# Convolution phase: a batch's multiplications and additions in frames of their own, and its tap mean on ScalarE

## The diff under test

In every batch but the last, the eight multiplications by `gain` stand in frames 2 to 9 of the next batch, now in place in `total`, and the eight additions to `mid` in frames 10 to 17; the store follows at frame 20 in place of 12. ScalarE's wait before it writes a `total` buffer anew is on the additions. For the windows 2 to 207 the mean of the taps' products is made by ScalarE, between its bends and a square, in place of VectorE. Four setup operations (`size`, `shift`) stand before and beside the layout of the taps.

```diff
--- before.py
+++ after.py
@@ -1412,7 +1412,7 @@
         rstd = sb("rstd", [P, 2, BANKS])
         bent = sb("bent", [P, 2, 2, C])
         total = sb("total", [P, 2, NT, C])
-        scaled = sb("scaled", [P, 2, C])
+        scaled = sb("scaled", [P, C])
         mid = sb("mid", [P, NT, C])
         bank = psum("bank", [P, 2, BANKS, C])
 
@@ -1491,7 +1491,7 @@
                     for g in range(2):
                         sp.wait_ge(conv_done, NT * v + BANKS * g + BANKS)
                         load_window(row_of_frame(v + 2), v % 2, g)
-                if f == NT + 4 and b > 0:
+                if f == 2 * NT + 4 and b > 0:
                     sp.wait_ge(finished, NT * b)
                     sp.dma_start(out[b * N - N:b * N, :].rearrange("(t p) c -> p t c", p=P), mid[:]
                                  ).then_inc(stored, 16)
@@ -1536,15 +1536,15 @@
                     pool.wait_ge(pool_added, adds_until(v - 1) - 4 + POOL_AT[g, j])
                 pool.tensor_tensor(row, row, bent[:, g, j - 1, :], ALU.add).then_inc(pool_added, 1)
 
-            def finish(b, t):
+            def scale(b, t):
                 pool.wait_ge(dve_added, adds_until(b * TO + TO - 1))
                 pool.wait_ge(pool_added, adds_until(b * TO + TO - 1))
-                if NT * b + t > 1:
-                    pool.wait_ge(finished, NT * b + t - 1)
-                pool.tensor_tensor(scaled[:, t % 2, :], total[:, b % 2, t, :], gain[:], ALU.mult).then_inc(gained, 1)
+                pool.tensor_tensor(total[:, b % 2, t, :], total[:, b % 2, t, :], gain[:], ALU.mult).then_inc(gained, 1)
+
+            def add_to_rows(b, t):
                 pool.wait_ge(gained, NT * b + t + 1)
                 pool.wait_ge(mid_loaded, 16 * b + 16)
-                pool.tensor_tensor(mid[:, t, :], mid[:, t, :], scaled[:, t % 2, :], ALU.add).then_inc(finished, 1)
+                pool.tensor_tensor(mid[:, t, :], mid[:, t, :], total[:, b % 2, t, :], ALU.add).then_inc(finished, 1)
 
             for w in range(2):
                 for c in range(2):
@@ -1559,7 +1559,9 @@
                     low(v + 2, v % 2, 1)
                 add(v, 1, 1)
                 if v >= TO and 2 <= v % TO < 2 + NT:
-                    finish(v // TO - 1, v % TO - 2)
+                    scale(v // TO - 1, v % TO - 2)
+                if v >= TO and 2 + NT <= v % TO < 2 + 2 * NT:
+                    add_to_rows(v // TO - 1, v % TO - 2 - NT)
 
         @block.scalar
         def _(act):
@@ -1584,6 +1586,12 @@
             def std_high_part(v, g):
                 act.wait_ge(std_turned, 2 * v + g + 1)
                 act.activation(high[:, g, :], bank[:, 1 - g, SPARE, 0:P], ACT.Copy).then_inc(std_high, 1)
+
+            def mean(w):
+
+                act.wait_ge(tap_done, 2 * w + 2)
+                act.wait_ge(full_done, 2 * w)
+                act.activation(tap_mean[:], tap_sum[:], ACT.Copy, scale=-1.0 / C).then_inc(mean_done, 1)
 
             def bend(v, g, j):
                 b, f = v // TO, v % TO
@@ -1592,7 +1600,7 @@
                 if f == 0:
                     to = total[:, b % 2, g * BANKS + j, :]
                     if b >= 2:
-                        act.wait_ge(gained, NT * (b - 1))
+                        act.wait_ge(finished, NT * (b - 1))
                 elif j in BY_DVE:
                     to = bank[:, g, j, :]
                 else:
@@ -1622,6 +1630,8 @@
                 square(v, 1, 1)
                 bend(v, 0, 0)
                 bend(v, 0, 3)
+                if v + 2 < STEPS:
+                    mean(v + 2)
                 square(v, 1, 3)
                 root(v, 1)
                 bend(v, 0, 1)
@@ -1647,8 +1657,12 @@
             done(dve.tensor_scalar(b_col[96:97, 1:2], b_col[96:97, 0:1], -1.0 / C, None, ALU.mult))
             done(dve.scalar_tensor_tensor(b_row[96:97, :], b_row[96:97, :], b_col[96:97, 1:2], sign[96:97, :],
                                           ALU.add, ALU.mult))
+            done(dve.scalar_tensor_tensor(size[:], gam[:], -1.0, gam[:], ALU.mult, ALU.max))
+            done(dve.tensor_scalar(size[:], size[:], TINY, None, ALU.max))
             dve.wait_ge(w_turned, 1)
             done(dve.tensor_copy(w_t[0:KS, :], bank[0:KS, 0, 0, :]))
+            done(dve.reciprocal(shift[:], size[:]))
+            done(dve.tensor_tensor(shift[:], shift[:], bet[:], ALU.mult))
             dve.wait_ge(taps_full, 1)
             done(dve.tensor_copy(taps[:], bank[:, 0, 1:3, :]))
             dve.wait_ge(consts, 3)
@@ -1714,17 +1728,13 @@
                 fill(w, w, 0)
                 fill(w, w, 1)
 
-            done(dve.scalar_tensor_tensor(size[:], gam[:], -1.0, gam[:], ALU.mult, ALU.max))
-            done(dve.tensor_scalar(size[:], size[:], TINY, None, ALU.max))
-            done(dve.reciprocal(shift[:], size[:]))
-            done(dve.tensor_tensor(shift[:], shift[:], bet[:], ALU.mult))
             done(dve.tensor_copy(shift_h[:], shift[:]))
             done(dve.tensor_tensor(shift_l[:], shift[:], shift_h[:].bitcast(F32), ALU.subtract))
             done(dve.tensor_tensor(row_of[:, 0:1], spot[:, 0:1], spot[:, 2:3], ALU.add))
             done(dve.tensor_copy(row_of[:, 1:2], spot[:, 1:2]))
             done(dve.tensor_scalar(row_of[:, 2:3], spot[:, 2:3], -1.0, None, ALU.mult))
-            done(dve.tensor_scalar(scaled[:, 0, :], shift_l[:].bitcast(F32), row_of[:, 1:2], None, ALU.mult))
-            done(dve.scalar_tensor_tensor(shift_rows[:], shift_h[:].bitcast(F32), row_of[:, 0:1], scaled[:, 0, :],
+            done(dve.tensor_scalar(scaled[:], shift_l[:].bitcast(F32), row_of[:, 1:2], None, ALU.mult))
+            done(dve.scalar_tensor_tensor(shift_rows[:], shift_h[:].bitcast(F32), row_of[:, 0:1], scaled[:],
                                           ALU.mult, ALU.add))
             done(dve.tensor_scalar(gain[:], size[:], 1.0 / TO, None, ALU.mult))
             for v in range(STEPS):
@@ -1752,7 +1762,6 @@
                 variance(v, 1, 2, 3)
                 add(v, 0, 3)
                 if v + 2 < STEPS:
-                    mean(v + 2)
                     fill(v + 2, v % 2, 0)
                 levels(v, 1)
             inverse(STEPS - 1, 1)
@@ -1773,12 +1782,12 @@
             for k in range(KC):
                 ins = pe.transpose(bank[0:KS, 0, 0, k * P:(k + 1) * P], w_raw[:, k, :], ident[:])
             ins.then_inc(w_turned, 1)
-            pe.wait_ge(setup, 6)
+            pe.wait_ge(setup, 8)
             for c in range(2):
                 ins = pe.matmul(bank[:, 0, 1 + c, :], pick[0:KS, c, :], w_t[0:KS, :], start=True, stop=True)
             ins.then_inc(taps_full, 1)
             pe.wait_ge(ones_done, 2)
-            pe.wait_ge(setup, 10)
+            pe.wait_ge(setup, 14)
 
             def wait_for_bank(v, g, j):
```

## The program it belongs to

```python
x = top_feat.reshape(b * n, t, c).swapaxes(1, 2)
y = conv_general_dilated(x, conv_w, window_strides=(1,), padding='VALID', feature_group_count=c)
y = swapaxes(y + conv_b[None, :, None], 1, 2)
mu = mean(y, axis=-1, keepdims=True)
var = mean(square(y - mu), axis=-1, keepdims=True)
ln = (y - mu) * rsqrt(var + 1e-5) * ln_gamma + ln_beta
act = where(ln >= 0, ln, 0.01 * ln)
out = mean(act, axis=1)          # over 26 windows
x = x_mid + out                  # x_mid: the layer's input
```

## The kernel as it stood

| | before |
|---|---|
| median of three runs | 5188.4 us (5186.5 to 5193.72) |
| profiled execution, its own time | 5187.07 us |
| its span | 5185.3 us |
| PE busy | 4764.5 us, 92% |
| DVE busy | 4450.8 us, 86% |
| ACT busy | 3595.7 us, 69% |
| POOL busy | 2409.2 us, 46% |

### Its profile

The page is one execution under the profiler, slowest core; times in us unless marked ns, Lnnn a source line. Parts: engine busy times, 40 slices in busy tenths (PEclk is TensorE's granted clock), DMA queues, the critical chain, the costliest instruction groups (busy, mean ns, idle before and its releaser), DMA issues. The chain is left out here.

```text
span 5185.3 us, 74776 instructions
## 1 busy us (share of the span) xinstructions
PE 4764.5 (92%) x23400; PEld 3557.9 (69%) x23400; DVE 4450.8 (86%) x7867; ACT 3595.7 (69%) x7598; POOL 2409.2 (46%) x1637
## 2 busy tenths in 40 slices
PE   7999899999999999699999799898989898898987
PEld 6888788888888888467776455565555555555655
DVE  4334499999999998599998799999999999999998
ACT  3333388888888887234343488898888888888887
POOL 1000000000000000334342488989898888989897
PEclk9999999999999999799999899999999999999999
DMA  5665533333333332334342444454544444444443
GB/s 187 214 214 194 159 91 98 97 88 94 98 94 88 97 97 71 127 120 144 126 158 86 120 131 152 138 152 131 154 126 147 143 145 145 145 145 143 149 138 122
DMA packets 471082, 682.57 MB, mean 132 GB/s; under 512 B 99873, under 2 KB 230945, under 8 KB 470690
## 3 DMA queue, kind: packets, MB, share of 16 engines
q1 hardware_dynamic: 470690, 677.79, 43.3%
HBM read 476.33 MB, written 201.33 MB: 131 GB/s over the span
## 5 line engine op out<-in xcount | busy, mean ns | idle before, releaser
L1798 PE MATMUL p_bank<-p_g_h,p_win 128*128 128x512 f32 (+1 forms) x3328 | 1419.9, 427 | 96.3 <-DVE p_total L1708 84.0
L1798 PE MATMUL p_bank<-p_g_l,p_win 128*128 128x512 f32 (+1 forms) x3328 | 1319.1, 396 | 0.0
L1537 POOL TENSOR_TENSOR p_total<-p_total,p_bent 128x512 f32<-128x512 f32 x800 | 1145.5, 1442 | 213.3 <-ACT p_bent L1602 213.3
L1798 PEld LDWEIGHTS p_bank<-p_g_h,p_win 128*128 128x128 f32 (+1 forms) x3328 | 631.8, 190 | 463.3 <-issue 278.6
L1527 POOL TENSOR_TENSOR p_g_l<-p_full,p_g_h 128x512 fp32r<-128x512 f32 (+1 forms) x416 | 710.4, 1708 | 88.4 <-ACT p_g_h L1569 75.4
L613 DVE TENSOR_REDUCE p_nmax<-p_score 128x1 f32<-128x1024 f32 x512 | 624.9, 1221 | 121.9 <-PE p_score L492 121.9
L430 POOL TENSOR_TENSOR p_res<-p_folded,p_rinv 128x256 f32<-128x256 f32 x128 | 78.7, 615 | 1387.4 <-DVE p_rinv L633 1386.5
L580 ACT ACTIVATE p_e_h<-p_turned 128x512 fp32r<-128x512 f32 x1024 | 556.8, 597 | 232.6 <-PE p_turned L504 232.4
L1798 PEld LDWEIGHTS p_bank<-p_g_l,p_win 128*128 128x128 f32 (+1 forms) x3328 | 634.8, 191 | 100.4
L620 DVE TENSOR_TENSOR p_e_l<-p_turned,p_e_h 128x512 fp32r<-128x512 f32 x1024 | 655.8, 682 | 11.1 <-ACT p_e_h L580 2.1
L570 ACT ACTIVATE p_expd<-p_score,p_nmax 128x1024 f32<-128x1024 f32 x512 | 574.4, 1122 | 10.7 <-DVE p_nmax L613 10.7
(11 more groups left out here) (189 smaller groups left out, 8169.7 us busy)
## 6 DMA issues: line engine op xcount, KB each, us to landing
p_win<-chosen SPq DMA_DIRECT2D x416, 256.0 KB, 2.9
p_win<-chosen SPq DMA_DIRECT2D x416, 192.0 KB, 3.2
p_f_win<-feat_rows SPq DMA_DIRECT2D x208, 256.0 KB, 3.8
p_f_win<-feat_rows SPq DMA_DIRECT2D x208, 192.0 KB, 4.2
p_x_tok<-in_x SPq DMA_DIRECT2D x16, 2048.0 KB, 9.6
qk_hi<-p_qk_out SPq DMA_DIRECT2D x64, 512.0 KB, 2.7
qk_lo<-p_qk_out SPq DMA_DIRECT2D x64, 512.0 KB, 3.6
v_split<-p_v_out SPq DMA_DIRECT2D x64, 512.0 KB, 3.2
```

What stands on the lines that cost most here:

```text
L1537: pool.tensor_tensor(row, row, bent[:, g, j - 1, :], ALU.add).then_inc(pool_added, 1)
L1798: ins = pe.matmul(bank[:, g, j, :], win[rows, v % 2, c, t * P:(t + 1) * P], gg[rows, v % 2, c, :], start=c == 0 and part == 0, stop=c == 1 ...
```

## A guess before measuring

GpSimd was taken to set the finishing frames, 11.89 us against 10.41 for plain ones. The terms gave 5188 - 72 + 41 - 3 = 5154 us, lowered to 5146 for VectorE's relief, range 5105 to 5176.

## On the chip

Change in run time: -1.4%.

| | before | after |
|---|---|---|
| median | 5187.47 us (5186.5 to 5193.72) | 5115.01 us (5113.18 to 5115.36) |
| ratio, 95% interval | | 0.9858 (0.9845 to 0.9871) |
| profiled execution, its own time | 5187.07 us | 5113.18 us |
| its span | 5185.3 us | 5111.1 us |
| PE busy | 4764.5 us | 4759.1 us |

A forecast was written before the change was run, and what follows sets the result against it.

The forecast's parts named there:

- A finishing frame: Convolution frame with a finished batch worked off beside it: claimed set by GpSimd, 11.89 us against 10.41 for a plain frame.
- Spreading: GpSimd's multiplications and additions, one per frame in 112 frames instead of both in 56: 83 us gained, 11 lost, net 72.
- The mean on ScalarE: Mean of the taps' products, before ScalarE's square: claimed to add 0.2 us to each of 206 frames, 41 us more.
- The mean's leaving VectorE: Mean claimed off the loop on VectorE; as VectorE is nearly full, part of its relief should count: 5154 to 5146 us.
- The setup: Setup divisions before the convolution's frames, moved earlier and done once: claimed about 3 us less.
- The strongest way to the other side: GpSimd's single operation holds VectorE's fill in 112 frames at half cost; spreading brings nothing: 5226 us; chance of slower 0.04.

## Afterwards

### Why the prediction was right in its time and wrong in two steps

The main cause of the 72 us: in 56 frames GpSimd had eight operations, waited for nothing and set the pace at 11.88 us; now 112 frames carry seven, GpSimd waits 0.22 us in each, and the frame takes 10.54 us, a plain one being 10.40. That this pays hangs on the mean having left VectorE. With the sixteen frames and the mean still on VectorE the kernel took 5319.6 us, 134 us more than before; with the mean on ScalarE and the old eight frames 5173.9 us, 12 us less; with both 5115.0.

- **A finishing frame was read as set by GpSimd. This step held.** From one of its multiplications to the next are 11.88 us in the kernel before, with no wait beyond 0.1 us. With the mean moved to ScalarE and both extra operations kept in eight frames it is 11.88 us again. The 11.88 us are not all work: eight operations that follow each other every 1.24 us where nothing holds them come to 9.9 us (an estimate), and most of the rest is time in which VectorE holds them.
- **Spreading was put at 72 us, as 83 gained and 11 lost.** The trace after gives 83 gained and 112 x 0.135 = 15 lost. The size was right for the kernel as changed. The reason was only half right: the operation does go into GpSimd's 1.38 us of waiting, but that it could do so without upsetting VectorE was taken for granted. By itself, with the mean on VectorE, spreading loses: frames of up to 13.7 us. That the same change also moved the mean is why this term came true, and the prediction did not see the link: so far it was luck.
- **The mean on ScalarE was put at 0.2 us a frame, 41 us. This step failed.** It was priced by one start-to-start distance, 0.21 us after the small root, and the trace shows 0.09 us. And ScalarE's bends were taken to be on the loop, when behind them its copy of the turned square roots (`p_high`) waits for a transpose of TensorE that ends 2.82 us after the first bend before and after. A plain frame stayed at 10.40 us. Making the mean twice on ScalarE took 5116.4 us. The Trainium skill, "Perfetto Trace Analysis", "Optimizing Scalar/DVE Operations", gives about 93 ns of fixed cost to a ScalarE operation on SBUF; the 0.09 us agrees.
- **The mean's leaving VectorE was called off the loop, and a round 8 us was granted for relief. This step failed too.** With sixteen finishing frames the mean on VectorE costs 205 us. The trace before showed it with 0.72 us in a finishing frame where a plain one shows 0.16, and that was the sign: it is held until GpSimd's operation ends. The large fill behind it (128 x 512) then comes only after that, at the same moment as GpSimd's next operation (within 0.06 us in the frames shown), and is held again, for 1.8 us where 0.74 would have done. With the scaled copy on VectorE such a frame takes 13.7 us in the mean; in the 22 frames of the same kernel in which the fill still came first, by 0.046 us or more, it takes 10.9 us. With a reciprocal of the same numbers there, which is not held, the kernel took 5115.9 us; with the scaled copy there, though its result was used for nothing, 5311.6 us. That pair settles it: neither VectorE's busy time nor the length of the small operation is at work, but that the small one is held ahead of the fill.
- **The setup was put at 3 us.** The traces give 33.66 against 30.78 us, 2.9. No run isolated it.
- **The strongest way to the other side** was GpSimd's single operation holding the fill in 112 frames at half the old cost each, 0.74 us, at 5226 us. The hold is there in all 112: the fill takes 1.23 us and not 0.74. But it costs the frame 0.135 us. Only with a held operation of VectorE ahead of the fill do such frames grow by more than that, by 1.8 us in the mean.

The kernel before had the same two holds in each of its 56 finishing frames, 0.72 us on the mean and 1.77 us on the fill, and was not the slower for them: with the mean gone and eight operations left, GpSimd's pace did not change. They count once GpSimd has an operation less. Then its low part starts just before the second fill and holds that too, for 1.78 us in place of 0.82, and a frame takes 13.66 us in place of 11.88.

The forecast of 5146 us was 31 us too high, nearly all of it the 41 us for ScalarE less the 8 granted. It also missed that its two large terms do not add: 134 us lost by the one (with the setup's 3 us) and 12 us gained by the other are 72 us gained together.

What stays open is what sets how far ahead the fill comes from frame to frame, and so how many frames are long: no run varied it.

### What to carry to other kernels

Where VectorE and GpSimd both work on SBUF, ask of each small VectorE operation ahead of a large one whether GpSimd can hold it: one that took 0.16 us in some frames and 0.72 in others is such a one, and the operation behind it can lose its turn by some hundredths of a microsecond. Move it to another engine or write it in a form that is not held, before spreading GpSimd's work over more frames. And price a moved operation by start-to-start distances at its own place, and look for the next wait on another engine before multiplying by the frames. To see whether an engine sets the pace, look for its waits and for the distance between its own operations, as its busy share holds time in which it is held, and the frames of another engine can be uneven beside it.

### What the runs showed of the hardware that was not expected

- Of the same 128 x 2 numbers beside a running GpSimd addition or multiplication, a scaled copy on VectorE took 0.71 us and a reciprocal 0.16 us. The Trainium skill, "SBUF — State Buffer", "Who interferes with whom", counts scaled copies among those that can take both ports; that it holds for two elements a row is what the 0.71 us shows.
- One lost turn can bring on others. With sixteen finishing frames and the mean on VectorE, a fill that started 0.02 us behind GpSimd's addition stood in a frame 3.26 us longer than a plain one, with two more holds behind it, and a stretch of 3 us followed in which TensorE ran at half its clock (0.50) after being busy for 4.82 of 7 us. In the kernel before, a fill 0.06 us behind was held for as long, and no hold of the second fill followed. With a scaled copy beside the mean on ScalarE, 46 fills recorded 0.026 to 0.047 us ahead of GpSimd's addition were held, and 22 recorded 0.046 to 0.156 us ahead were not.
- On ScalarE an operation on 128 x 2 between two large ones is shown with 0.20 us and moves the next by 0.09 to 0.10 us.
